# Second attention of a two-block kernel: how scores are formed and how their maxima are taken off

## The diff under test

A unit of work is now one PSUM bank: two heads of a group against one half of their key positions, 4 units a group. The keys of four heads are one stationary tile of 128 x 128; the values of each head stand in a tile of their own whose other rows are zero, so one product of 128 rows and 512 columns gives both heads' scores. The zeros come by DMA from a zeroed DRAM tensor, 10 transfers of 512 KB. Keys and values are loaded batch by batch, in 192 transfers instead of 96 of twice the size. The maxima are taken bank by bank, three units ahead, and go to the exponentials as their bias; identity products are gone. The 8 context products of a group, which stood in two halves, are issued together. The projections of keys and values for two batches and other small pieces stand at other places in the order.

```diff
-        EX = sb("EX", [128, 3, HPG, 2 * S])
-        VS = sb("VS", [128, 2, GPP, S], fp32r)
-        KS = sb("KS", [128, 2, GPP, S], fp32r)
+        EX = sb("EX", [128, 2, HPG, 2 * S])
+        VS = sb("VS", [128, 2, GPB, HPG, S], fp32r)
+        KS = sb("KS", [128, 2, GPB, S], fp32r)
...
+            sp.wait_ge(s["wt_clear"], 1)
+            sp.dma_start(scratch["zero"], WT[:, :, :].rearrange("p r n -> p (r n)")).then_inc(s["zeros_out"], 16)
...
+            def kv_load(b, heads=range(HPG)):
+
+                for t in (TPB * b, TPB * b + 1):
+                    sp.wait_ge(kv_out[t % KVR], 16 * (t // KVR + 1))
+                if b < 2:
+                    sp.wait_ge(s["kv_clear"], 16 * N_CLEAR)
+                else:
+
+                    sp.wait_ge(s["s1_ps"], UPG * GPB * (b - 1))
                 for j in heads:
-                    for dst, parts in ((VS, (0, 1, 0)), (KS, (2, 2, 3))):
+                    for dst, parts in ((VS[:, b % 2, :, j, :], (0, 1, 0)), (KS[:, b % 2, :, :], (2, 2, 3))):
                         for n, o in enumerate(parts):
-                            src = scratch["kv"][o, cols(p), :].rearrange(
+                            src = scratch["kv"][o, b * S:(b + 1) * S, :].rearrange(
                                 "(g j d h) c -> j d g (h c)", j=HPG, d=DH, h=2)[j]
-                            sp.dma_start(dst[32 * j + DH * n:32 * j + DH * n + DH, p % 2, :, :].bitcast(fp32), src
-                                         ).then_inc(kv_in[p], 16)
+                            sp.dma_start(dst[32 * j + DH * n:32 * j + DH * n + DH].bitcast(fp32), src
+                                         ).then_inc(kv_in[b], 16)
+
+            def kv_clear(n):
+
+                if n == 0:
+                    sp.wait_ge(s["c0_read"], B)
+                    sp.wait_ge(s["zeros_out"], 16)
+                if n < 2 * GPB:
+                    dst = VS[:, n // GPB, n % GPB, :, :].rearrange("p j s -> p (j s)")
+                else:
+                    dst = KS[:, n - 2 * GPB, :, :].rearrange("p g s -> p (g s)")
+                sp.dma_start(dst.bitcast(fp32), scratch["zero"]).then_inc(s["kv_clear"], 16)
...
-            def maxima(g, h):
-
-                bank = bank_s1(g, 2 * h)
-                dve.wait_ge(s["s1_ps"], HPG * g + 2 * h + 2)
-                v.tensor_reduce(nm1[:, g % 4, 2 * h:2 * h + 2, :],
-                                P[:, bank:bank + 2, :].rearrange("p j (h s) -> p (j h) s", h=2),
+            def maxima(k):
+
+                dve.wait_ge(s["s1_ps"], k + 1)
+                v.tensor_reduce(nm1[:, k // UPG % 4, k % UPG, :],
+                                P[:, bank_s1(k), :].rearrange("p (j s) -> p j s", j=2),
                                 AX.X, ALU.max, negate=True).then_inc(s["nm1_ready"], 1)
...
             for g in range(NG):
-                for j in range(HPG):
-                    act.wait_ge(s["f1_ps"], HPG * g + j + 1)
-                    if g >= 4 and j == 0:
+                for i in range(UPG):
+                    k, h = UPG * g + i, i % 2
+                    act.wait_ge(s["nm1_ready"], k + 1)
+                    if k == 0:
+
+                        act.wait_ge(s["down_done"], summed(NP))
+                    if g >= 4 and i == 0:
                         act.wait_ge(s["c1_ps"], g - 3)
-                    for h in range(2):
+                    for n in range(2):
+                        j = i // 2 * 2 + n
                         last = sc.activation(ex1(g, j)[:, h * S:(h + 1) * S],
-                                             P[:, bank_s1(g, j), h * S:(h + 1) * S],
-                                             ACT.Exp, accum_out=Z1[:, g % 4, j, h:h + 1])
+                                             P[:, bank_s1(k), n * S:(n + 1) * S],
+                                             ACT.Exp, bias=nm1[:, g % 4, i, n:n + 1], accum_out=Z1[:, g % 4, j, h:h + 1])
                     last.then_inc(s["e1_ready"], 1)
...
-            def subtract(g, half):
-
-                pe.wait_ge(s["nm1_ready"], 2 * g + half + 1)
-                for j in (2 * half, 2 * half + 1):
-                    mm(P[:, bank_s1(g, j), :], identr[:, :],
-                       nm1[:, g % 4, j, :].unsqueeze(2).broadcast_to([128, 2, S]), start=False, stop=True,
-                       skip_group_check=True).then_inc(s["f1_ps"], 1)
...
+            def scores(k):
+
+                g, i = divmod(k, UPG)
+                b = g // GPB
+                if k % (UPG * GPB) == 0:
+                    pe.wait_ge(kv_in[b], 16 * 6 * HPG)
+                claim(bank_s1(k), "e1_ready", k + 1)
+                mm(P[:, bank_s1(k), :], KS[:, b % 2, g % GPB, i % 2 * D:i % 2 * D + D],
+                   VS[:, b % 2, g % GPB, i // 2 * 2:i // 2 * 2 + 2, :].rearrange("p j s -> p (j s)"),
+                   start=True, stop=True).then_inc(s["s1_ps"], 1)
```

More of the change, by code:

```diff
@@ L38 @@
 GT = HPG * DH * 2
+UPG = 4
+NU = NG * UPG
+LEAD = 3
 KVR = 4
@@ L99, in two_block_adaln @@
             EX3 = between.enter_context(nc.sbuf_tensor("EX3", [128, HPG, 2 * S], fp32))
+            EX2 = between.enter_context(nc.sbuf_tensor("EX2", [128, HPG, 2 * S], fp32))
         hidh = sb("hidh", [128, 4, PT], fp32r)
@@ L106, in ex1 @@
             r = (g + 2) % 4
-            return EX[:, r, j, :] if r < 3 else EX3[:, j, :]
+            return EX[:, r, j, :] if r < 2 else (EX2, EX3)[r - 2][:, j, :]
         stage1 = tmp[:, :, :].rearrange("p r n -> p (r n)")[:, 0:FP]
@@ L152, in two_block_adaln @@
         kvs = sb("kvs", [128, KVR, 4, D], fp32r)
-        nm1 = sb("nm1", [128, 4, HPG, 2], fp32r); Z1 = sb("Z1", [128, 4, HPG, 2])
+        nm1 = sb("nm1", [128, 4, UPG, 2]); Z1 = sb("Z1", [128, 4, HPG, 2])
         rz1 = sb("rz1", [128, 4, HPG, 2])
@@ L170, in two_block_adaln @@
                  "q1_ps", "q1_sb", "kv_ps",
-                 "kvs_ready", "ident_round", "s1_ps", "nm1_ready", "f1_ps", "e1_ready", "rz_ready", "qs_ready", "c1_ps",
-                 "o1_ready", "gated", "x1_ready", "v_step", "pool_const"]
+                 "kvs_ready", "s1_ps", "nm1_ready", "e1_ready", "rz_ready", "qs_ready", "c1_ps",
+                 "o1_ready", "zeros_out", "kv_clear", "gated", "x1_ready", "v_step", "pool_const"]
         for k in range(4):
@@ L177, in two_block_adaln @@
         kv_out = [sem(f"kv_out{r}") for r in range(KVR)]
-        kv_in = [sem(f"kv_in{p}") for p in range(NP)]
+        kv_in = [sem(f"kv_in{b}") for b in range(B)]
         ao_out = [sem(f"ao_out{b}") for b in range(B)]
@@ L227, in gates_used @@
             return C0 * (q + 1) if q < NP * E else NP * E * C0 + q - NP * E + 1
+        N_CLEAR = 2 * GPB + 2
         N_LD = {"ld_c": 3, "ld_i": 1, "ld_mod0": 1, "ld_mod1": 1, "ld_b": 7, "ld_w0": 3, "ld_v0": 2, "ld_up0": 2, "ld_down0": 2, "ld_w1": 6, "ld_r1": 2}
@@ L379, in _ @@
                     gate_load(p * E + e)
+                    if p == 0:
+                        kv_clear(e - GR)
+                    if p == 1 and e < GR + 2:
+                        kv_clear(e + GR)
                     if p >= 2 and e == GR + 1:
@@ L382, in _ @@
                     if p == NP - 1 and e > GR + 1:
-                        kv_load(0, [2 * (e - GR - 2), 2 * (e - GR - 2) + 1])
+                        kv_load(e - GR - 2)
                 if p + 1 < NP:
@@ L390, in _ @@
             kv_store(1, 1)
-            kv_load(1)
+            load_experts_1(0)
             kv_store(2)
-            load_experts_1(0)
+            kv_load(2)
             attention_out(0)
-            kv_load(2)
+            kv_load(3)
             attention_out(1)
             load_experts_1(1)
+            kv_load(4)
             attention_out(2)
             kv_store(3)
-            kv_load(3)
+            kv_load(5)
             attention_out(3)
             load_experts_1(2)
+            kv_load(6)
             attention_out(B - 4)
+            kv_load(7)
             attention_out(B - 3)
@@ L541, in attention_residual @@
                 nc.gpsimd.tensor_tensor(X[:, ts, :], X[:, ts, :], AO[:, ts, :], ALU.add).then_inc(s["x1_ready"], 1)
-            pool.wait_ge(s["ld_i"], 16 * N_LD["ld_i"])
-            nc.gpsimd.tensor_copy(identr[:, :], ident[:, :]).then_inc(s["ident_round"], 1)
             clear(0)
@@ L745, in gate_rows @@
                 dve.wait_ge(s["wt_clear"], 1)
+                dve.wait_ge(s["zeros_out"], 16)
                 v.tensor_copy(gr[:, :], P[0:B, bank_mod[1], ROWS_AT:ROWS_AT + 2 * D]).then_inc(s["gate_sb"], 1)
@@ L920, in _ @@
                     kv(TPP * (p - 2) + (2, 3, 6, 14).index(i))
-                if p == NP - 1 and i == 17:
-                    kv(TPP * (p - 1))
-            def maxima(g, h):
-                bank = bank_s1(g, 2 * h)
-                dve.wait_ge(s["s1_ps"], HPG * g + 2 * h + 2)
-                v.tensor_reduce(nm1[:, g % 4, 2 * h:2 * h + 2, :],
-                                P[:, bank:bank + 2, :].rearrange("p j (h s) -> p (j h) s", h=2),
+            def maxima(k):
+                dve.wait_ge(s["s1_ps"], k + 1)
```

(137 more changed lines are left out.)

1 line of the change is left out of this document (removed).

## The computation

```python
def _L1_attn_ref(x, Wq, bq, Wk, bk, Wv, bv, temperature):
    b, t, d = x.shape                      # 8, 256, 128
    h = temperature.shape[0]               # 16
    dh = d // h
    q = (x @ Wq + bq).reshape(b, h, dh, t)
    k = (x @ Wk + bk).reshape(b, h, dh, t)
    v = (x @ Wv + bv).reshape(b, h, dh, t)
    attn = jnp.einsum('bhdt,bhds->bhts', k, v) * temperature
    attn = jax.nn.softmax(attn, axis=-1)
    out = jnp.einsum('bhdt,bhts->bhds', q, attn)
    return out.reshape(b, t, d)
```

## Baseline

| | |
|---|---|
| time, median of 3 runs | 455.33 us (450.26 to 471.47) |
| span of the profiled execution | 457.7 us |
| TensorE busy | 420.0 us (92%) |
| VectorE busy | 352.1 us (77%) |
| ScalarE busy | 319.1 us (70%) |
| GpSimd busy | 253.6 us (55%) |
| DMA moved | 44.72 MB, mean 98 GB/s |
| second attention, exponentials | first at 202.4, last at 333.2 us |

### Its profile

The page is one execution under the profiler, slowest core; times in us unless marked ns, Lnnn a source line. Parts: engine busy times, 40 slices in busy tenths (PEclk is TensorE's granted clock), DMA queues, the critical chain, the costliest instruction groups (busy, mean ns, idle before and its releaser), DMA issues.

```text
span 457.7 us, 8077 instructions
## 1 busy us (share of the span) xinstructions
PE 420.0 (92%) x2336; PEld 284.0 (62%) x2336; DVE 352.1 (77%) x859; ACT 319.1 (70%) x930; POOL 253.6 (55%) x277
## 2 busy tenths in 40 slices
PE   8989778899799898979999999999999999999995
PEld 6667566578577576744444444444467777788782
DVE  4768796776998969885978897497855788778763
ACT  4275558789598685755899899699984575675551
POOL 3302237788786785830254456344547875666653
PEclk9899999999999999995999999799999999999998
DMA  6721012132023143646325245501316333433640
GB/s 182 224 66 52 0 55 86 46 95 64 29 95 101 37 141 104 174 100 137 113 56 119 83 121 95 146 13 25 106 24 180 119 131 111 126 114 101 192 121 23
DMA packets 45819, 44.72 MB, mean 98 GB/s; under 512 B 5700, under 2 KB 33932, under 8 KB 45776
## 3 DMA queue, kind: packets, MB, share of 16 engines
q1 hardware_dynamic: 45776, 44.21, 35.2%
HBM read 37.76 MB, written 6.44 MB: 97 GB/s over the span
## 4 chain that ended last, share of the span: by engine, by line
PE 26%; DVE 10%; POOL 8%; issue 7%; ACT 3%; DMA 2%; SPq 0%; POOLq 0%; DVEq 0%; ACTq 0%
POOL hidl L483 7%; PE P L1572 6%; PE P L1581 5%; PE P L1561 4%; DVE nm L928 3%; PE P L1283 3%; PE P L1285 2%; PE P L1284 2%; ACT EX L1207 1%; DVE tmp L993 1%; DMA G<-gate_rows 1%; DVE P L985 1%; PE P L1425 1%; DVE SC L622 1%; PE P L1393 1%
## 5 line engine op out<-in xcount | busy, mean ns | idle before, releaser
L483 POOL TENSOR_TENSOR hidl<-tmp,hidh 128x512 fp32r<-128x512 f32 x116 | 149.4, 1298 | 66.7 <-ACT hidh L1150 60.2
L1150 ACT ACTIVATE hidh<-tmp 128x512 fp32r<-128x512 f32 (+1 forms) x116 | 73.1, 630 | 60.7 <-DVE tmp L993 30.8
L1207 ACT ACTIVATE EX<-P 128x256 f32<-128x256 f32 x256 | 94.7, 392 | 20.6 <-PE P L1572 19.6
L928 DVE TENSOR_REDUCE nm<-P 128x4 fp32r<-128x1024 f32 x64 | 77.3, 1220 | 25.5 <-PE P L1561 24.9
L1283 PE MATMUL P<-XH,WH 128*128 128x512 f32 x172 | 74.6, 433 | 5.4 <-DVE tmp L890 3.5
L1285 PE MATMUL P<-XL,WH 128*128 128x512 f32 x172 | 67.8, 394 | 0.0
L1284 PE MATMUL P<-XH,WL 128*128 128x512 f32 x172 | 67.5, 393 | 0.0
L527 POOL TENSOR_TENSOR qs<-qT,rz 128x128 f32<-128x128 f32 x64 | 25.2, 416 | 73.9 <-DVE rz L936 73.9
L890 DVE TENSOR_TENSOR tmp<-P,G 128x512 f32<-128x512 f32 x64 | 43.3, 685 | 19.5 <-issue 9.6
L1207 ACT ACTIVATION_READ_ACCUMULATOR EX<-P 128x1 f32 x256 | 55.6, 217 | 0.0
L1283 PE MATMUL P<-hidh,WH 128*128 128x512 f32 (+1 forms) x124 | 50.0, 403 | 4.2 <-POOL hidl L483 3.4
(11 more groups left out here) (144 smaller groups left out, 718.4 us busy)
## 6 DMA issues: line engine op xcount, KB each, us to landing
G<-gate_rows SPq DMA_DIRECT2D x56, 256.0 KB, 3.3
kv_parts<-kvs SPq DMA_DIRECT2D x16, 256.0 KB, 3.9
VS<-kv_parts SPq DMA_DIRECT2D x48, 64.0 KB
KS<-kv_parts SPq DMA_DIRECT2D x48, 64.0 KB
G<-gate_rows SPq DMA_DIRECT2D x8, 224.0 KB, 3.0
G<-gate_rows SPq DMA_DIRECT2D x8, 192.0 KB, 3.3
G<-gate_rows SPq DMA_DIRECT2D x8, 160.0 KB, 2.9
X<-in_x SPq DMA_DIRECT2D x4, 256.0 KB, 3.0
```

The lines of the kernel that those rows point to most:

```text
L483: nc.gpsimd.tensor_tensor(hidl[:, u % 4, :], source, hidh[:, u % 4, :].bitcast(fp32), ALU.subtract).then_inc(s["low_ready"], 1)
L928: v.tensor_reduce(nm1[:, g % 4, 2 * h:2 * h + 2, :], P[:, bank:bank + 2, :].rearrange("p j (h s) -> p (j h) s", h=2), AX.X, ALU.max, negat ...
L1150: sc.activation(hidh[k, u % 4, :], source[k], ACT.Copy).then_inc(s["high_ready"], 1)
L1207: last = sc.activation(ex1(g, j)[:, h * S:(h + 1) * S], P[:, bank_s1(g, j), h * S:(h + 1) * S], ACT.Exp, accum_out=Z1[:, g % 4, j, h:h + 1])
```

## Measured

New time over old: 1.0298, so slower.

| | before | after |
|---|---|---|
| time, median of 4 runs | 453.44 us | 464.53 us (463.18 to 465.21) |
| span of the profiled execution | 457.7 us | 462.6 us |
| first to last exponential of the second attention | 202.4 to 333.2 us | 201.5 to 339.0 us |
| TensorE busy | 420.0 us | 400.1 us |
| ScalarE busy | 319.1 us | 338.2 us |

The changed kernel is slower: ratio 1.0298, 95% interval [1.0236, 1.036]. Some executions of the kernel before are disturbed (up to 471 us); the ratios leave them out, so a ratio can differ from the quotient of the medians, and 464.53 / 1.0298 = 451.1 us is what the kernel before takes in them. The two profiled executions are 4.9 us apart. Between the first and the last exponential the changed kernel is 6.7 us longer (137.5 us against 130.8); the first comes 0.9 us earlier, and what follows the last is 0.9 us shorter.

A forecast was written before the change was run, and what follows sets the result against it. The prediction took TensorE to bound the second attention before and ScalarE after. It summed 455.3 + 4.3 (stage) - 1 (earlier first exponential) + 2 (packing) to about 461 us, 8 times in 10 between 450 and 472.

The forecast's parts named there:

- The pace of an exponential: Second attention, ScalarE: spacing of exponential starts, put 0.10 us longer each with the bias from a tile.
- the limit of the stage: Second attention: TensorE gets well below ScalarE, whose work alone becomes 139.3 us and which takes TensorE's place.
- The stage grows by 4.3 us: Second attention: it can't shrink and adds 4.3 us to the 455.3 us of the kernel before.
- 25.6 us of new work: ScalarE in the second attention: 256 exponentials, each 0.10 us slower with a bias from a tile.
- 21.3 us of idle time: ScalarE in the second attention before: 135 us less 113.7 us busy, room for the added work.
- the earlier start: Second attention: the first exponential comes about 1 us earlier, which is taken off the sum.
- packing: Second attention: imperfect packing of the work costs about 2 us, which is added to the sum.
- within 2%: Whole kernel: forecast outcome that its time changes by no more than 2% either way, chance 0.50.
- The loads of keys and values just fit: Load queue: 192 loads instead of 96, about 8 us for each batch of some 16 us, besides the context stores.
- The strongest way to the other side: Second attention: biased exponentials keep 0.36 us, kernel takes about 438 us; chance of over 2% faster 0.17.
- TensorE is the limit before: Second attention before the change: TensorE looks like the limit, busy 127.03 of 135 us against ScalarE's 113.74.

## Review

### Why the prediction was right, and where its size was off

The main cause of the measured outcome is the exponentials' bias from a tile. It makes ScalarE, which had room, the engine that sets the second attention. Three pairs of kernels show its price. In the kernel before with its identity products taken out, the bias took the time from 456.15 to 465.75 us, 9.6 us, with the clock at 0.58 in both; 465.75 us is also what the changed kernel takes (464.53), though scores, reductions and loads are the old ones there. In the changed kernel with the loads of two batches put ahead of the stores they stood behind, taking the bias away gave back 11.9 us (461.77 to 449.91), with the clock at 0.87 in both. In the changed kernel as it is it gave back 7.3 us (464.53 to 457.24). What the bias bought, a TensorE without identity products, was worth nothing by itself: with them taken out of the kernel before, and no bias, the time was 456.15 us, ratio 1.0106, as TensorE's clock fell from 0.92 to 0.58.

Point by point:

- *The pace of an exponential rises by 0.10 us when its bias comes from a tile, as the first attention's rows show.* Right: starts 0.45 us apart instead of 0.35. The Trainium skill ("ScalarE: Activation LUTs", section "What ACT_TABLE_LOAD costs") says that each [128,1] pointer operand adds about 93 ns to an activation; these traces agree, with 0.10 us.
- *TensorE gets well below ScalarE, which takes its place as the limit of the stage.* Right: 102.0 and 127.7 us of 135. The waits turned round: ScalarE's for TensorE's products fell from 19.6 to 0 us before an exponential.
- *The stage grows by 4.3 us, which is 25.6 us of new work less 21.3 us of idle time, less 1 for the earlier start, plus 2 for packing: 5.3 us in all, about 461 us.* The time lay in the range (464.5 of 450 to 472), but the ratio is 1.0298, outside "within 2%", which had the largest chance. Against the very execution from which the idle time was read, of 457.7 us, the changed one was 4.9 us longer. That this is so close is in part luck, as two terms missed in opposite directions: ScalarE's busy time rose by 19.1 us and not by 25.6 (a likely reason is that the pace counts only where exponentials follow each other without a gap), and its idle time in the stage was 7.3 us and not 2. The term that was mis-sized for the ratio is the idle time that the new work was to fill, 21.3 us. More than half of it, 11.9 us, stood in two stretches in which TensorE's clock was low, the first and the last of these rows (us, busy time of TensorE, its weight loads, VectorE, ScalarE, GpSimd, each with its instructions; clock, DMA share, GB/s):

```profile
204.00:220.00 16.00, 15.85 (x60) 8.05 (x64) 9.58 (x17) 8.06 (x41) 1.52 (x4) 0.57 0.61 121
220.00:287.00 67.00, 62.75 (x523) 29.45 (x523) 56.92 (x104) 62.38 (x308) 33.22 (x62) 1.00 0.42 99
287.00:297.00 10.00, 10.00 (x53) 4.39 (x53) 4.33 (x9) 6.05 (x31) 3.46 (x5) 0.66 0.54 151
```

  The mean clock of that whole execution was 0.969, and five later executions of the same kernel, of 448.6 to 453.4 us, had 0.981 to 0.994. That those behind the ratio, of about 451 us, had less time at the low clock too, and so less idle time to fill, is an inference; they have no trace. The pairs above show how much of the new work does go into idle time: the bias put 25.6 us of pace on ScalarE and cost 9.6 to 11.9 us where no late load stood beside it, so some 14 to 16 us were filled and not 21.3. A bias of zeros put into the kernel before, whose subtraction stayed, cost 23.9 us, but only about 10 of them at full clock (an estimate from 5.0 us for the 128 exponentials from the 33rd on); the rest goes with a stretch of 50 us at a clock of 0.53.
- *Packing costs 2 us.* Too little: of 200 to 335 us ScalarE was idle for 7.3 us, 3.9 of them before copies of contexts and 3.0 before exponentials whose maxima were late.
- *The loads of keys and values just fit.* Wrong: the issue time was right (8 us a batch), but what a load stands behind in the queue's order was not looked at. Batch 2's began at 225.0 us behind four stores that waited for VectorE, and TensorE waited 4.0 us. It is a second cause, mostly hidden by the first: with two loads put ahead of the stores the changed kernel gained 2.8 us, which is not clear of the noise, and without the bias 7.3 us, which is.
- *The strongest way to the other side: the biased exponential keeps its pace and the kernel takes 438 us.* It didn't keep it. And 438 us was not reached even with no bias at all and the loads in time: that kernel took 449.9 us, a ratio of 0.997. In its chain from 200 to 325 us VectorE's maxima have 23.8% and the exponentials 22.4%, and ScalarE waited 12.6 us for contexts; which of these would have to give way first was not tested.
- *TensorE is the limit before, 127.03 of 135 us busy.* Its products lead the chain before: identity products, contexts and scores have 47.6% of it from 220 to 285 us. But the busy share promised more than there was: in the kernel that subtracts nothing and has its loads in time TensorE was busy for 109.9 of the same 135 us, ScalarE kept its old pace, and the time was that of the kernel before. The Trainium skill ("Perfetto Trace Analysis", section "Identifying the Most-Contended Engine") says that matmul busy time is no good measure of how near TensorE is to its limit; it goes by the share of peak arithmetic and the weight loads' busy share instead. The trace fits that, with 61 of 135 us for the weight loads in the kernel before, but no run here tests that share as a measure.

### What to carry to other kernels

Before an operand is moved from a product into an activation, look for the same form elsewhere in the trace and compare starts, not durations: 0.10 us is nothing for one instruction, but for 256 it was 25.6 us of pace, of which 10 to 12 us reached the kernel's time. Idle time that stands in a stretch at the lower clock may be missing in the next execution; ask first at which clock the stretch ran that holds it. And work taken off TensorE was no gain here where its clock fell: look at the granted clock of the stretch after every such cut.

### What the runs showed of the hardware that was not expected

- Taking matmuls away slowed the rest. With identity products the stage had a granted clock of 0.92, without them 0.58 (0.50 from 250 to 320 us without a bias, and from 250 to 330 us with one). What TensorE did before it first fell, at about 210 us: from 203 us on scores and small pieces between them, with gaps in which it waited for ScalarE to free a bank, as here in the kernel without identity products and bias.

```profile
205.77 0.50 PE L1563 MATMUL P<-VS,KS 24*128 24x256 f32 x4 [1.23 <-ACT EX L1209]
...
208.69 0.50 PE L1563 MATMUL P<-VS,KS 24*128 24x256 f32 x4 [0.96 <-ACT EX L1209]
```

  From 250 to 320 us it was busy for 69.85 of 70 us, and the clock was 0.50 all the same. The padded scores, 128 products of 128 rows and 512 columns instead of 256 on 24 rows, kept 0.87 in the changed kernel, though TensorE was busy for less of the stage (102.0 against 121.3 us with the bias on the old scores). No run here separates what of the difference kept the clock up. Identity products alone do not: the kernel before with a bias of zeros has them all and fell to 0.50 from 290 to 330 us.
- The recorded duration of an activation grows while ScalarE runs without a gap, and starts keep their distance: in the changed kernel the exponentials' durations go from 450 to 1186 ns, with starts 0.45 us apart throughout the stretches shown. Means of durations (655 ns, against 392 before) overstate the slowdown more than twofold.
